# Five key blocks of 118, weighting products of 256 columns, and high halves shared by two engines

### Which function is being tuned?

```python
kv_input = jnp.concatenate([xn, ln], axis=1)
kv = kv_input @ Wkv + bkv
...
sim = jnp.einsum('bhid,bhjd->bhij', q, k)
attn = jax.nn.softmax(sim, axis=-1)
out = jnp.einsum('bhij,bhjd->bhid', attn, v)
...
x = x + jnp.tanh(g_xattn[0]) * attention(...)
x = x + jnp.tanh(g_ffn[0]) * mixture_of_experts(...)   # 8 experts, top 2, and a shared one
```

### What does the change do?

The keys, tokens and context together, are cut into five blocks of 118 (the last has 117 keys), each padded to 128 columns for the transpose. The DMA transposes all five blocks, so TensorE's context transposes, ScalarE's copy and `pt_c` go. Two query tiles are weighted together, in products of 256 columns. GpSimd makes the highs of tiles 0 and 2, ScalarE those of 1 and 3. GpSimd clears the padding once at the start. The values are computed in the same blocks of keys. Three small steps between weightings move from after the first to after the second tile's scores.

```diff
--- before.py
+++ after.py
@@ -22,8 +22,10 @@
 TILES = BATCH * QT
 KEYS = SEQ + CTX
 KT = QT + 1
-PADDED = KT * P
-HI_POOL, HI_ACT = (0, 1, 2), [3]
+KB = 118
+PADDED = KT * KB
+ABREAST = 2
+HI_POOL, HI_ACT = (0, 2), (1, 3)
 
 UNITS = BATCH * HEADS
 INNER = HEADS * P
@@ -140,9 +142,7 @@
         scaled = sb("scaled", [P, 2 * QT])
 
         halves = sb("halves", [P, 2, QT, KT, 2, P], F16)
-        pt = sb("pt", [P, 2, 2 * QT, SEQ], F16)
-        pt_c = sb("pt_c", [CTX, 2, 2, SEQ], F16)
-        ident_h = sb("ident_h", [P, P], F16)
+        pt = sb("pt", [P, 2, 2 * KT, SEQ], F16)
         wo = pt[:, 1, :, :].rearrange("p k q -> p (k q)")[:, 0:2 * INNER].bitcast(F32).rearrange("p (h o) -> p h o", o=P)
 
         w_s = sb("w_s", [P, W_BLOCKS + W_SLOTS, 2, INTER], F16)
...
@@ -229,11 +228,11 @@
 
                 sp.wait_ge(lo_done, u * QT + t + 1)
                 if u > 1:
-                    sp.wait_ge(weighed, (u - 1) * QT + t + 1)
+                    sp.wait_ge(weighed, (u - 1) * (QT // ABREAST) + t // ABREAST + 1)
                 elif u == 1 and t == 0:
                     sp.wait_ge(sums_ready, 1)
                 sp.dma_start_transpose(pt[:, p, :, t * P:(t + 1) * P],
-                                       halves[:, p, t, 0:QT, :, :].rearrange("q k a c -> q (k a c)")).then_inc(landed[p][t], 16)
+                                       halves[:, p, t, :, :, :].rearrange("q k a c -> q (k a c)")).then_inc(landed[p][t], 16)
 
             for u in range(UNITS):
                 for t in range(QT):
@@ -264,7 +263,7 @@
             pool.affine_select(out=ident[:, :], in_=ident[:, :], compare_op=ALU.not_equal, fill=1.0, base=0,
                                pattern=[[-1, P]], channel_multiplier=1).then_inc(pool_step, 1)
             pool.wait_ge(pool_step, 3)
-            pool.tensor_copy(ident_h[:, :], ident[:, :]).then_inc(consts, 1)
+            pool.memset(halves[:, :, :, :, :, KB:].rearrange("q p t k a c -> q (p t k a) c"), 0.0).then_inc(consts, 1)
 
             steps = [3]
 
@@ -295,8 +294,7 @@
                     pool.wait_ge(scaled_ready, u + 1)
                 if u > 1:
                     pool.wait_ge(landed[p][t], u // 2 * 16)
-                    pool.wait_ge(ctx_turned, u - 1)
-                pool.tensor_scalar(halves[:, p, t, :, 0, :], probs[:, p, t, :, :], scaled[:, p * QT + t:p * QT + t + 1], 1.0,
+                pool.tensor_scalar(halves[:, p, t, :, 0, 0:KB], probs[:, p, t, :, :], scaled[:, p * QT + t:p * QT + t + 1], 1.0,
                                    ALU.mult, ALU.mult).then_inc(hi_pool, 1)
 
             def ln_factors(b):
@@ -440,16 +438,8 @@
                 act.wait_ge(scaled_ready, u + 1)
                 if not isinstance(u, int) or u > 1:
                     act.wait_ge(landed[p][t], pair_of(u) * 16)
-                    act.wait_ge(ctx_turned, u - 1)
-                act.activation(halves[:, p, t, :, 0, :], probs[:, p, t, :, :], ACT.Copy,
+                act.activation(halves[:, p, t, :, 0, 0:KB], probs[:, p, t, :, :], ACT.Copy,
                                scale=scaled[:, p * QT + t:p * QT + t + 1]).then_inc(hi_act, 1)
-
-            def keep_context(u, p):
-
-                act.wait_ge(ctx_turned, u + 1)
-                act.wait_ge(weighed, u * QT)
-                act.activation(pt_c[:, p, :, :].rearrange("k a q -> k (a q)"), ps_t[0][0:CTX, :].bitcast(F16),
-                               ACT.Copy).then_inc(ctx_kept, 1)
 
             def weights_high(c):
 
@@ -480,8 +470,8 @@
 
                 if ahead:
                     exponentials(u + 2, 0, p)
-                keep_context(u, p)
                 if behind:
+                    high(u + 1, 1, 1 - p)
                     high(u + 1, 3, 1 - p)
                 if ahead:
                     exponentials(u + 2, 1, p)
@@ -496,16 +486,16 @@
                 for s in range(2):
                     for c in range(PREP):
                         values_high(b * (2 * QT) + (QUERY_JOBS + s * PREP + c),
-                                    b * (KT * INNER) + ((s * PREP + c) // 2 * INNER + c % 2 * SEQ), P, c)
+                                    b * (KT * INNER) + ((s * PREP + c) // 2 * INNER + c % 2 * SEQ), KB, c)
                         if (s, c) in ((0, 2), (1, 2)):
                             exponentials(0, b * 2 + s, 0)
             for n in range(MEDIA_JOBS):
                 at = (n // 2 * KT + QT) * INNER + n % 2 * SEQ
-                values_high(QUERY_JOBS + TOKEN_JOBS + n, at, CTX, n)
+                values_high(QUERY_JOBS + TOKEN_JOBS + n, at, KEYS - QT * KB, n)
             for t in range(QT):
                 exponentials(1, t, 1)
-                if t == 1:
-                    high(0, QT - 1, 0)
+                if t in HI_ACT:
+                    high(0, t, 0)
             act.wait_ge(sums_ready, 1)
             act.activation(o_bias[:, 0:1], ps_sums[:, 0:1], ACT.Identity,
                            bias=cols[:, C_BO:C_BO + 1]).then_inc(act_step, 1)
...
@@ -677,8 +666,8 @@
 
                 done, order = (hi_pool, HI_POOL) if t in HI_POOL else (hi_act, HI_ACT)
                 dve.wait_ge(done, u * len(order) + order.index(t) + 1)
-                dve.scalar_tensor_tensor(halves[:, p, t, :, 1, :], probs[:, p, t, :, :], scaled[:, p * QT + t:p * QT + t + 1],
-                                         halves[:, p, t, :, 0, :], ALU.mult, ALU.subtract).then_inc(lo_done, 1)
+                dve.scalar_tensor_tensor(halves[:, p, t, :, 1, 0:KB], probs[:, p, t, :, :], scaled[:, p * QT + t:p * QT + t + 1],
+                                         halves[:, p, t, :, 0, 0:KB], ALU.mult, ALU.subtract).then_inc(lo_done, 1)
 
             def weights_low(c):
 
...
@@ -910,7 +899,7 @@
                 pe.matmul(dst, w[0], x[1], start=False, stop=False)
                 return pe.matmul(dst, w[1], x[0], start=False, stop=stop)
 
-            pe.sem_inc(weighed, QT)
+            pe.sem_inc(weighed, QT // ABREAST)
             pe.wait_ge(zeros_ready, 1)
             for _ in range(WARM_UP):
                 pe.matmul(ps_t[0][:, :], zeros[:, 0:P], zeros[:, :], start=True, stop=True)
@@ -1001,41 +990,22 @@
                     last = split_product(ps_s[bank][:, at:at + n], (g_hi[:, q], g_lo[:, q]), (kv_hi[:, k], kv_lo[:, k]))
                 last.then_inc(scores_ready, 1)
 
-            def turn_context(u, p):
-
-                pe.wait_ge(lo_done, u * QT + QT)
-                if not isinstance(u, int) or u > 0:
-                    pe.wait_ge(ctx_kept, u)
-                dst = ps_t[0][:, :].bitcast(F16)
-                for t in range(QT):
-                    for a in range(2):
-                        at = a * SEQ + t * P
-                        last = pe.transpose(dst[0:CTX, at:at + P], halves[:, p, t, QT, a, 0:CTX], ident_h[:, :])
-                last.then_inc(ctx_turned, 1)
-
             def weigh(u, p, t):
 
-                at, to = u * P + seq_of(u, HEADS) * (KT * INNER - INNER), seq_of(u, HEADS) * SEQ
-                if t < QT:
-                    pe.wait_ge(landed[p][t], pair_of(u) * 16 + 16)
-                    to = to + t * P
-                else:
-                    pe.wait_ge(ctx_kept, u + 1)
-                for k in range(QT) if t < QT else [QT]:
-                    v_at, dst_at = at + k * INNER, to
+                at, to = u * P + seq_of(u, HEADS) * (KT * INNER - INNER), seq_of(u, HEADS) * SEQ + t * P
+                for i in range(ABREAST):
+                    pe.wait_ge(landed[p][t + i], pair_of(u) * 16 + 16)
+                q = slice(t * P, (t + ABREAST) * P)
+                for k in range(KT):
+                    v_at, dst_at, n = at + k * INNER, to, min(KB, KEYS - k * KB)
                     if not isinstance(u, int):
 
                         v_at, dst_at = (pe.snap(a, min_val=0, max_val=top) for a, top in
-                                        ((v_at, V_COLS - P), (dst_at, BATCH * SEQ - (P if t < QT else SEQ))))
+                                        ((v_at, V_COLS - P), (dst_at, BATCH * SEQ - ABREAST * P)))
                     v = bass.ds(v_at, P)
-                    if t < QT:
-                        q = slice(t * P, (t + 1) * P)
-                        last = split_product(ps_o[:, bass.ds(dst_at, P)], (v_hi[:, v], v_lo[:, v]),
-                                             (pt[:, p, 2 * k, q], pt[:, p, 2 * k + 1, q]), start=False, stop=False)
-                    else:
-                        last = split_product(ps_o[:, bass.ds(dst_at, SEQ)], (v_hi[0:CTX, v], v_lo[0:CTX, v]),
-                                             (pt_c[:, p, 0, :], pt_c[:, p, 1, :]), start=False, stop=False)
-                return last
+                    last = split_product(ps_o[:, bass.ds(dst_at, ABREAST * P)], (v_hi[0:n, v], v_lo[0:n, v]),
+                                         (pt[0:n, p, 2 * k, q], pt[0:n, p, 2 * k + 1, q]), start=False, stop=False)
+                last.then_inc(weighed, 1)
 
             def turn(u, p, ahead=True, between=None):
 
@@ -1044,14 +1014,10 @@
```

(24 more changed lines are left out.)

### What does the profiler show before the change?

The page is one execution under the profiler, slowest core; times in us unless marked ns, Lnnn a source line. Parts: engine busy times, 40 slices in busy tenths (PEclk is TensorE's granted clock), DMA queues, the critical chain, the costliest instruction groups (busy, mean ns, idle before and its releaser), DMA issues.

```text
span 246.3 us, 6603 instructions
## 1 busy us (share of the span) xinstructions
PE 231.8 (94%) x2212; PEld 152.9 (62%) x2212; DVE 216.9 (88%) x504; ACT 162.5 (66%) x305; POOL 93.3 (38%) x120
## 2 busy tenths in 40 slices
PE   7999999999999999999989899879999999999992
PEld 2845344656777677767757577637757566656562
DVE  2589999999999999999999988982989998878786
ACT  2489799476977777887847776554675655665651
POOL 6500000430444432344429433098665931131310
PEclk9799999999999999999999999999999999999998
DMA  6980000075566676666595559743000000100001
GB/s 225 422 368 3 1 1 0 3 170 128 130 141 145 139 170 140 141 145 134 132 170 128 132 114 144 159 100 85 4 0 3 0 0 0 45 0 0 0 1 43
DMA packets 71546, 23.81 MB, mean 97 GB/s; under 512 B 67758, under 2 KB 71015, under 8 KB 71399
## 3 DMA queue, kind: packets, MB, share of 16 engines
q1 hardware_dynamic: 71328, 23.47, 39.2%
q10 hardware_dynamic: 199, 0.09, 0.1%
HBM read 6.26 MB, written 0.52 MB: 28 GB/s over the span
## 4 chain that ended last, share of the span: by engine, by line
DVE 47%; PE 24%; issue 18%; ACT 6%; POOL 2%; DVEq 2%; ACTq 0%; POOLq 0%
DVE halves L680 15%; DVE w_att L665 11%; DVE x_tok L846 6%; DVE v_lo L823 5%; ACT g_hi L535 4%; PE ps_s L909 3%; PE ps_s L911 2%; PE ps_s L910 2%; PE ps_t L916 2%; POOL halves L299 2%; DVE w_s L688 2%; PE ps_o L909 2%; PE ps_t L909 2%; PE ps_t L911 2%; PE ps_t L910 2%
## 5 line engine op out<-in xcount | busy, mean ns | idle before, releaser
L299 POOL TENSOR_SCALAR halves<-w_att,scaled 128x640 f16<-128x640 f32 x48 | 45.0, 954 | 101.2 <-DVE scaled L674 101.2
L437 ACT ACTIVATE w_att<-w_att,shift 128x589 f32<-128x589 f32 (+1 forms) x64 | 49.9, 781 | 31.4 <-DVE w_att L665 31.3
L680 DVE SCALAR_TENSOR_TENSOR halves<-w_att,scaled,halves 128x640 f16<-128x640 f32 x64 | 58.6, 936 | 1.2 <-POOL halves L299 1.2
L665 DVE TENSOR_SCALAR_CACHE_REDUCE w_att<-ps_s 128x589 f32<-128x589 f32 (+1 forms) x64 | 48.3, 765 | 2.7 <-PE ps_s L911 2.7
L909 PE MATMUL ps_o<-pt,v_hi 128*128 128x128 f16 x256 | 47.6, 220 | 3.0 <-DMA pt<-halves 3.0
L910 PE MATMUL ps_o<-pt,v_hi 128*128 128x128 f16 x256 | 47.3, 219 | 0.0
L911 PE MATMUL ps_o<-pt,v_lo 128*128 128x128 f16 x256 | 47.3, 219 | 0.0
L909 PE MATMUL ps_s<-kv_hi,g_hi 128*128 (+2 forms) x128 | 37.0, 290 | 0.8 <-DVE w_att L665 0.8
L910 PE MATMUL ps_s<-kv_lo,g_hi 128*128 (+2 forms) x128 | 36.9, 289 | 0.0
L530 ACT ACTIVATE v_hi<-ps_s 128x512 f32<-128x512 f32 x36 | 21.5, 598 | 21.9 <-PE ps_s L911 21.8
L911 PE MATMUL ps_s<-kv_hi,g_lo 128*128 (+2 forms) x128 | 31.1, 289 | 0.0
(11 more groups left out here) (168 smaller groups left out, 492.3 us busy)
## 6 DMA issues: line engine op xcount, KB each, us to landing
w_s<-in_w_ffn SPq DMA_DIRECT2D x1, 3456.0 KB, 15.5
pt<-halves SPq DMA_TRANSPOSE x64, 2.8
x_tok<-in_x SPq DMA_DIRECT2D x2, 256.0 KB, 5.1
w_att<-in_wk_t SPq DMA_DIRECT2D x1, 512.0 KB, 5.0
w_att<-in_wq_t SPq DMA_DIRECT2D x1, 512.0 KB, 5.9
w_att<-in_wv_t SPq DMA_DIRECT2D x1, 512.0 KB, 7.0
pt<-in_L_xattn_Wo SPq DMA_DIRECT2D x1, 512.0 KB, 7.9
out<-x_tok SPq DMA_DIRECT2D x1, 256.0 KB, 2.3
```

The source lines that it names most:

```text
L299: pool.tensor_scalar(halves[:, p, t, :, 0, :], probs[:, p, t, :, :], scaled[:, p * QT + t:p * QT + t + 1], 1.0, ALU.mult, ALU.mult).then_i ...
L437: act.activation(e, e, ACT.Exp, scale=-1.0, bias=shift[:, c], accum_out=denom[:, c]).then_inc(exp_done, 1)
L665: dve.tensor_scalar(w_att[:, bass.ds((p * QT + t) * PADDED, KEYS)], ps_s[bank][:, 0:KEYS], -EXP_SCALE, None, ALU.mult, ALU.min, accum_out= ...
L680: dve.scalar_tensor_tensor(halves[:, p, t, :, 1, :], probs[:, p, t, :, :], scaled[:, p * QT + t:p * QT + t + 1], halves[:, p, t, :, 0, :], ...
```

### What were the times without the change?

| what | value |
|---|---|
| time, median of 3 runs | 248.37 us (248.37 to 248.52) |
| the profiled execution's own time | 248.11 us |
| its span in the trace | 246.3 us |
| PE busy | 231.8 us (94%) |
| DVE busy | 216.9 us (88%) |
| ACT busy | 162.5 us (66%) |
| POOL busy | 93.3 us (38%) |
| DMA queue q1, share of 16 engines | 39.2% |
| DVE busy in the stretch 60 to 80 us | 19.90 us |
| DVE busy in the stretch 140 to 160 us | 17.71 us |

### Did it help?

The kernel now needs 6.1% more time.

The kernel after takes 263.38 us (median of 4 runs, 261.88 to 265.49) against 248.37 us before (248.35 to 248.52): the ratio is 1.0609, with a 95% interval of 1.0536 to 1.0682. The profiled execution took 263.42 us. The page of the kernel after begins so; the slices are 6.5 us each.

A forecast was written before the change was run, and what follows sets the result against it. VectorE was taken to bound early attention units, its waits for TensorE to lengthen late ones. Nine early units at 0.2 us, five late at 0.35 and 0.8 for the last gave about 4.4 us less: 244.0 us, range 241.0 to 248.0.

The forecast's parts named there:

- VectorE sets the pace of the early units: Attention loop: early units run at VectorE's pace, so cheaper low halves save 0.2 us per unit, 1.8 us over nine.
- Work removed per unit: Attention loop, per unit: four low halves each 0.05 us cheaper on VectorE; TensorE products 3.3 us instead of 3.75, 0.45 less.
- The wait ahead of the third maximum: Attention loop: VectorE newly waits about 0.8 us there, because the second tile lands a transpose later.
- a wait of a microsecond that goes: Late units: VectorE's wait of about a microsecond for TensorE, ahead of the second maximum, disappears.
- The transpose: DMA queue: 1.23 us grows to about 1.54 us per transpose, 6.2 us per unit, close to late VectorE work, about 6.3.
- The strongest case against: Ten-block transpose costs say 1.9 us; queue needs 7.6 us per unit and paces early units: 251 us; slower given 0.12.
- Highs shared evenly: Last unit: sharing the highs between GpSimd and ScalarE returns 0.6 to 1 us of four lows' 4.34 us; 0.8 summed.

### Why was the prediction wrong?

The forecast was 244.0 us, faster; the kernel took 263.4 us against 248.4 us.

The main cause is the speed of the DMA transposes, and it is a matter of address. The narrower tile of probabilities moved the two tiles of the transposes, source and destination, so that they start 192 bytes past a multiple of 256 bytes. The rate of a transpose under way fell from about 290 to about 210 GB/s. With 64 unused bytes ahead of them the changed kernel took 255.4 us instead of 263.4 us; with 192 unused bytes put into the unchanged kernel it took 255.3 us instead of 248.3 us. The Trainium skill, "DMA: Bandwidth & Descriptors", section "How a descriptor splits into AXI transactions", says that a descriptor which does not start at a multiple of 256 bytes fetches from the boundary below it and pays for the bytes it drops. By that rule a 256-byte row that begins 192 bytes past a boundary would take 14 beats instead of 8, an estimate of 1.75 times the read; the traces agree in kind, with 290 / 210 = 1.4 times. The packets of the changed kernel held about 250 bytes each (1.97 MB in 7,893 packets from 80 to 92 us). Which side of the transfer, read or write, is the slow one was not separated.

The rest was taken apart from there, one part at a time: with one tile per weighting again, 251.6 us (3.8 us less); with the high halves shared out as in the old kernel as well, 248.6 us (3.0 us less), which is the old time, at a ratio of 1.0015 (0.9974 to 1.0055). The shares depend on the order of undoing. In the misaligned kernel, weighting tiles apart alone gave 8.2 us back (255.2 us).

- **VectorE sets the pace of the early units: this step failed.** VectorE was busy for 19.90 of 20 us there, so the prediction took its work for the unit's time, priced 0.2 us off each unit and left the time from a transpose's issue to its landing out of the sum. But a ring was nearly as long, that is, a chain of dependences that starts at an instruction of one unit and comes back to the same instruction of the next. In the changed kernel it sets the pace: second low half 0.78, landing 3.41, issue 0.46, pair weighting 1.81, scores 0.80, maximum 0.78, in sum 8.04 us, over VectorE's own 7.1. In the old kernel, with nothing changed but eight blocks made ten, landings of 3.1 us instead of 2.8 cost 6.6 us (255.0 us). There the ring ran through the first tile, and five of eight units took 8.04 to 8.06 us; in these five that tile's low half also ran for 1.28 to 1.47 us instead of about 0.98. There was next to no slack behind that full engine.
- **Work removed per unit: right in size, but it made no unit shorter.** A low half was to save 0.05 us; its median fell from 0.876 to 0.828 us. Thirty products of 0.11 us for a unit's weighting were right too: the fifteen of one pair took 1.65 us and some start-up. But the unit went from 7.27 to 8.1 us. What the removed work did was to pay for the longer transposes: the old kernel with ten blocks took 255.0 us, and the new one, with ten blocks too but with the address, the pairing and the highs put back, took 248.6 us.
- **The wait ahead of the third maximum: seen, but placed and priced wrongly.** The prediction had 0.8 us of it in five late units, set off against a wait of a microsecond that goes. It measured 0.95 to 1.23 us in nearly every early unit as well. Pairing alone, in the old kernel, cost 3.3 us (251.7 us).
- **The transpose: the wrong quantity.** The prediction scaled the queue's 1.23 us to 1.54 us and asked whether four fit into a unit. The queue's time was even less, 1.44 us, and 1.34 us with the address mended. What counted was issue to landing, 3.5 us instead of 2.8, and the rate was taken as fixed.
- **The strongest case against:** the prediction had named a transpose that costs more than its share, at 251 us. The suspect was right, the reason (a full queue) and the size were not.
- **Highs shared evenly: half the sum.** The last four low halves went from 4.34 to 3.55 us, as forecast. Not in the sum was the loop's first turn, where ScalarE makes a high half only after an exponential that waits for VectorE, and VectorE waits 1.62 us twice for it. That turn took 10.2 us, and 7.1 us with the highs shared out as in the old kernel.
- **The clock.** One landing of 4.21 us left TensorE idle for 2 us, and the granted clock of the next stretches was 0.74 and 0.50 (1.2 GHz); that unit took 11.7 us. It is a follow-up cost of late landings, and not what makes the loss: this execution took 263.4 us at a mean granted clock of 0.953, and another took the same 263.4 us at 0.98.

An attempt to take the weighting out of the ring by making the third scores earlier gave 255.1 us with good addresses and 256.2 us without: TensorE then waited 1.2 us for the bank it had to overwrite, and the unit was 7.68 us in both.

### What carries over to other kernels?

A full engine does not prove that it alone sets the pace: follow one unit's result through transfer, product and queue back to the same instruction of the next unit, and compare the round with the engine's work. A ring within some tenths of a microsecond of it turns longer landings into time. After a change of any tile's size, look at where the tiles behind it start. Tiles of a transpose that started at multiples of 256 bytes were fast here and those 192 bytes past one slow; no other place was tried, so whether a multiple of 128 would do is open. The rate of a transfer under way in the trace (here 290 or 210 GB/s) shows at once whether they are.

### What was not expected of the hardware?

The rate of a DMA transpose within SBUF depends on the start address by 1.4 times, with eight blocks as with ten, while the queue's time per transpose (1.23 us for eight blocks) does not show it. A shift of 192 bytes per partition in an otherwise unchanged kernel cost 2.95% (2.3 to 3.7%). With the good address, eight blocks or ten, the transposes reach 293 or 294 GB/s in their best slices from 80 to 92 us.
